# Weights multiplied ahead of the propagation, R one tile ahead, masked rows in a buffer of their own, two accumulators per parity in step 1

**Profile.** One profiled execution on the slowest core, in us unless ns is written; L12 is line 12 of the kernel. 1 busy time (PEld: TensorE's weight loads), 2 busy tenths in 40 slices (PEclk: granted clock), 3 DMA queues, 4 the chain that ended last, 5 costly groups with the idle time before them and its releaser, 6 DMA issues.

```text
span 4006.9 us, 47324 instructions
## 1 busy us (share of the span) xinstructions
PE 3014.4 (75%) x13650; PEld 1511.8 (38%) x13650; DVE 2670.6 (67%) x5183; ACT 1946.2 (49%) x3106; POOL 551.6 (14%) x787
## 2 busy tenths in 40 slices
PE   4579977999999999955376667677767676776676
PEld 3334434444444444432132333333323332333333
DVE  4476677667666766742877677677767776776671
ACT  3334433444445445423365545654665565456541
POOL 3300101011011111100012210111121101111111
PEclk9689998999999999978687888888888888888888
DMA  4211221122212212214010100110100011001100
GB/s 161 78 45 66 77 75 51 68 75 80 82 62 79 83 61 79 85 40 161 7 44 26 35 26 26 43 35 26 39 33 32 26 43 35 26 26 43 35 25 28
DMA packets 101760, 217.32 MB, mean 54 GB/s; under 512 B 25524, under 2 KB 42164, under 8 KB 94897
## 3 DMA queue, kind: packets, MB, share of 16 engines
q1 hardware_dynamic: 101552, 215.44, 15.8%
HBM read 136.17 MB, written 79.23 MB: 54 GB/s over the span
## 4 chain that ended last, share of the span: by engine, by line
issue 48%; PE 33%; POOLq 6%; DVE 4%; POOL 3%; ACT 2%; another core or an unknown queue 1%; DMA 1%; SPq 1%; DVEq 0%; ACTq 0%
PE pZ L1017 4%; PE pT L1062 4%; PE pA L1079 4%; PE pA L1080 4%; PE pA L1081 4%; PE pR L1081 3%; PE pR L1079 3%; PE pR L1080 3%; PE pL L1052 2%; POOL xah L410 2%; PE pT L1071 2%; POOLq L427 1%; POOLq L423 1%; POOLq L429 1%
## 5 line engine op out<-in xcount | busy, mean ns | idle before, releaser
L736 DVE SCALAR_TENSOR_TENSOR masked<-E,cols 128x3327 bf16<-128x3327 f32 x212 | 793.7, 3744 | 16.0 <-issue 0.5
L546 ACT ACTIVATE ring<-pT 128x512 f16<-128x512 f32 (+1 forms) x546 | 307.3, 567 | 912.4 <-PE pT L1062 903.5
L1079 PE MATMUL pA<-XA,ring 128*128 128x512 f16 x1352 | 527.4, 390 | 0.0
L1080 PE MATMUL pA<-XA,ring 128*128 128x512 f16 x1352 | 524.3, 388 | 0.0
L1081 PE MATMUL pA<-XA,ring 128*128 128x512 f16 x1352 | 523.0, 387 | 0.0
L1052 PE MATMUL pL<-K,qs 128*128 128x512 bf16 (+1 forms) x1092 | 295.6, 415 | 225.9 <-DVE E L723 181.2
L723 DVE TENSOR_SCALAR_CACHE_REDUCE E<-pL 128x512 f32<-128x512 f32 (+1 forms) x364 | 229.1, 653 | 353.9 <-PE pL L1052 346.2
L1071 PE MATMUL pT<-ring,minus_eye 128*128 128x512 f16 (+1 forms) x546 | 212.9, 390 | 294.0 <-ACT ring L546 294.0
L1062 PE MATMUL pT<-ident,E 128*128 128x128 f32 x1352 | 220.6, 293 | 261.1 <-DVE cols L945 189.9
L1017 PE MATMUL pZ<-U,xT 128*128 128x512 f32 x832 | 395.4, 620 | 18.7 <-ACT xT L450 18.7
L552 ACT ACTIVATE ring<-pT 128x512 f16<-128x512 f32 (+1 forms) x546 | 307.9, 564 | 71.3 <-PE pT L1071 71.3
(11 more groups left out here) (179 smaller groups left out, 4658.2 us busy)
## 6 DMA issues: line engine op xcount, KB each, us to landing
AD<-rt_dram SPq DMA_DIRECT2D x26, 1664.0 KB, 6.7
AD<-in_adj_dram SPq DMA_DIRECT2D x25, 1663.5 KB
rt_dram<-ring SPq DMA_DIRECT2D x156, 256.0 KB, 2.0
zt<-h_plus_z SPq DMA_DIRECT2D x52, 256.0 KB, 2.7
h_plus_z<-XN SPq DMA_DIRECT2D x26, 256.0 KB, 2.1
xa_next<-xah SPq DMA_DIRECT2D x26, 256.0 KB, 2.1
h_plus_z<-zt SPq DMA_DIRECT2D x26, 256.0 KB, 2.0
XA<-xa_next SPq DMA_DIRECT2D x2, 3328.0 KB, 20.8
```

Of the source, the lines that this page charges most:

```text
L546: nc.scalar.activation(ring[slot][:, 0:m, 0:P], pT[bank][:, 0:m, :], ACT.Copy).then_inc(hi_made, 1)
L736: nc.vector.scalar_tensor_tensor(out=choice[:, 0:N], in0=E[par][:, 0:N], scalar=c["t"], in1=E[par][:, 0:N], op0=ALU.is_gt, op1=ALU.mult, a ...
L1079: nc.tensor.matmul(acc[:, :], whi, xhi, start=(b == 0), stop=False)
L1080: nc.tensor.matmul(acc[:, :], whi, xlo, start=False, stop=False)
```

**Timings so far.**

| what | before |
|---|---|
| median of 3 runs | 4008.07 us |
| profiled execution, its own time | 4008.7 us |
| its span in the profile | 4006.9 us |
| mean granted TensorE clock | 0.89 of full speed |
| TensorE busy (matmul) | 3014.4 us, 75% |
| VectorE busy | 2670.6 us, 67% |
| ScalarE busy | 1946.2 us, 49% |
| GpSimd busy | 551.6 us, 14% |

**Reference program.**

```python
def _adj_from_feats(Xa, W1, W2, W3):          # D_ATTN = 64
    logits = (Xa @ W1) @ W2 @ (Xa @ W3).T
    ...                                       # keep the top-p part of each row
    return jax.nn.softmax(masked, axis=1)

R = S / jnp.clip(S.sum(axis=1, keepdims=True), 1e-12)     # S = adj + eye
Xf, Xa = (X, X)                                           # X = relu(layernorm(x))
for s in range(2):
    A = _adj_from_feats(Xa, W1, W2, W3)
    Xf = R @ Xf
    Xa = A @ Xa
    Z = Z + (Xf @ U1s[s] + Xa @ U2s[s])                   # each U is 512 x 512
Y = X + Z
return x + layernorm(Y) * gamma + beta
```

**Change tried.** By associativity the last step's weights are multiplied ahead. `R(R X) U1_1 + (R X) U1_0` becomes `R T` plus Z rows, with `T = R (X U1_1) + X U1_0`. Phase 0 makes `P = X U1_1` and `q0 = X U1_0`, with a scale from the weights' norms. `A1 (A0 X) U2_1` becomes `A1 B` with `B = (A0 X) U2_1`, made in step 0 beside `(A0 X) U2_0`. Step 1 then has no products with U and turns no new rows.

In step 0 the groups of A(i) and R(i+1) form one sequence of 14 groups; R(0) is multiplied ahead of the loop, while VectorE searches for tile 0. The logits of tile i+2 come in parts of two chunks. In step 1 the masked row goes to its own buffer `EM`; the logits of tile i+2 are made at the start of tile i, between the turned groups. All 7 groups have a slot of their own (`wide_ring`), R(i+1) is multiplied behind A(i), and A and R have an accumulator for each parity. The U buffers, `XN`, `xT` and `unread` are reused for these. The core of the diff:

```diff
-    xa_next = nc.dram_tensor("xa_next", [T, P, 2 * D], f16).ap()
+    q0_dram = nc.dram_tensor("q0_dram", [T, P, D], f32).ap()
+    b_next = nc.dram_tensor("b_next", [T, P, 2 * D], f16).ap()
+    t_next = nc.dram_tensor("t_next", [T, P, 2 * D], f16).ap()
...
+        EM = U[:, 0:NP]
...
+        acc_A, acc_R = [pA[:, :], pB], [pR[:, :], pZ[:, :]]
...
             def phase0(i, j, par):
+                if has(i, 1):
+                    turn_h(i + 1, 1 - par)
                 pe.wait_ge(xT_made, i + 1)
                 query_key(i, par)
+                pe.wait_ge(p_lo, i + 1)
+                times(pP[par], stage[par][0], Ua, p_made)
+                pe.wait_ge(q0_taken, i + 1)
+                times(pQ[par], stage[par][0], Ub, q0_made)
+                query_W2(i, par)
...
+            for q in range(NG):
+                turn(q, q % 2, q, AD)
+                if q >= 1:
+                    take_hi(q - 1, (q - 1) % RING, (q - 1) % 2, q - 1)
+                if q >= 2:
+                    product(q - 2, (q - 2) % RING, q - 2, pR[:, :], XB)
+                if q in (1, 3):
...
+                    logits(0, q // 2, 0, q // 2)
+
+            def step0(i, j, par):
+                of_chunks = {7: (0, 1), 9: (2, 3), 10: (4, 5), 12: (6,)}
+                for m in range(PERIOD if has(i, 1) else NG + 2):
+                    n, slot, bank = group(i, par, m)
+                    if m == 0:
+                        pe.wait_ge(mask_made, i + 1)
+                    if m == NG and has(i, 1):
+                        pe.wait_ge(adj_scaled, 2 * (i + 2))
+                    if m < NG:
+                        turn(n, bank, m, E[par])
+                    elif has(i, 1):
+                        turn(n, bank, m - NG, AD)
...
+                    if 2 <= m < NG + 2:
+                        product(n, slot, m - 2, pA[:, :], XA)
+                    else:
+                        product(n, slot, (m - 2) % NG, pR[:, :], XB)
+                    if m in of_chunks and has(i, 2):
+                        logits(0, i + 2, j + 1, par, of_chunks[m])
+                    if m == 9:
+                        turn_Xa(i)
+                    if m == 10:
+                        times_U2_0(i)
+                    if m == 11:
+                        query_W2(T + i)
+                    if m == 12:
+                        times_U2_1(i)
...
+            multiply_R(0, 0)
+            multiply_R(1, 1)
...
+            def step1(i, j, par):
+                if has(i, 2):
+                    logits(1, i + 2, j + 1, par, (0, 1))
+                pe.wait_ge(mask_made, T + i + 1)
+                for q in range(NG + 1):
+                    if q < NG:
+                        if q == 0 and not is_tile(i, 0):
+                            pe.wait_ge(lo_left1, i * NG)
+                        if q >= 2:
+                            pe.wait_ge(lo_left1, i * NG + q - 1)
+                        turn_blocks(q % 2, q, EM, turned1)
+                    if q >= 1:
+                        pe.wait_ge(hi_made1, i * NG + q)
+                        subtract_hi((q - 1) % 2, wide_ring[q - 1], q - 1, hi_taken1)
+                    if has(i, 2) and q + 2 < NCH:
+                        logits(1, i + 2, j + 1, par, (q + 2,))
+                if not isinstance(i, int) or i >= 2:
+                    pe.wait_ge(z_summed, i - 1)
+                for q in range(NG):
+                    pe.wait_ge(lo_left1, i * NG + q + 1)
+                    last = products(acc_A[par], lambda b: (wide_ring[q][:, b % GB, 0:P], wide_ring[q][:, b % GB, P:2 * P]), XA, q)
+                last.then_inc(A_done, 1)
+                if not is_tile(i, 0) and has(i, 1):
+                    pe.wait_ge(z_summed, i)
+                    multiply_R(i + 1, 1 - par)
...
             def step1(i, j, par):
+                if has(i, 2):
+                    take_logits(1, i + 2, par)
+                if not is_tile(i, 0):
+                    sum_Z(i - 1, j if par else j - 1, 1 - par)
...
+                def between(k):
+                    if k == "threshold":
+                        dve.wait_ge(turned1, (i + 1) * NG)
+
+                if has(i, 1):
                     search(1, i + 1, 1 - par, between, LEVELS)
```

More of the change, by code:

```diff
@@ L136, in build_top_p_gnn @@
         OWN = 2
+        q0_stage = [E[i][:, 2 * D:3 * D] for i in range(2)]
+        ones = E[1][:, 3 * D:3 * D + P]
         halving = sb("halving", [P, ALL_PASSES], f32)
@@ L202, in build_top_p_gnn, with tiles, is_tile, has @@
         x_chunks = (range(0, 4), range(4, 2 * J1 + 2), range(2 * J1 + 2, T - 1))
[L204 to L218, removed]
+        full = (T - 1) * P
+        def tiles(engine, body):
+            body(0, 0, 0)
+            body(1, 0, 1)
+            with engine.Fori(1, PAIRS - 1) as j:
+                body(j * 2, j, 0)
+                body(j * 2 + 1, j, 1)
+            body(T - 2, PAIRS - 1, 0)
+            body(T - 1, PAIRS - 1, 1)
+        def is_tile(i, k):
+            return isinstance(i, int) and i == k
+        def has(i, ahead):
+            return not isinstance(i, int) or i + ahead < T
+        def row_block(dram, i):
+            return dram[bass.ds(i, 1), :, :].rearrange("o p d -> (o p) d")
+        PERIOD = 2 * NG
+        assert PERIOD % 2 == 0 and 2 * PERIOD % RING == 0 and NG + 4 <= PERIOD
+        def group(i, par, m):
+            k = par * PERIOD + NG + m
+            return i * PERIOD + NG + m, k % RING, k % 2
+        def is_store(k, slot):
+            return k % PERIOD < NG and k % RING == slot
+        def stores_per_pair(slot):
+            return sum(is_store(k, slot) for k in range(2 * PERIOD))
+        def stored_by(j, par, m, slot):
+            return j * stores_per_pair(slot) + sum(is_store(k, slot) for k in range(par * PERIOD + NG + m - RING + 1))
         @block.sync
         def _(sp):
-            full = (T - 1) * P
             def load_w():
@@ L266, in load_q @@
                              q_dram[s, bass.ds(i, 1), :, :].rearrange("o r c -> (o r) c")).then_inc(q_in[par], 16)
[L268 to L276, removed]
-                else:
[L278 to L309, removed]
-                else:
-                    sp.wait_ge(y_done, i + 2)
-                    if last:
-                        sp.dma_start(out[full:N, :], x_rows[0:TAIL, :]).then_inc(out_stored, 16)
-                    else:
-                        sp.dma_start(out[bass.ds(i * P, P), :], x_rows[:, :]).then_inc(out_stored, 16)
@@ new lines, in step0 @@
+            def step0(i, j, par):
+                if has(i, 2):
+                    sp.wait_ge(logits_made, (i + 1) * NCH)
+                    load_q(0, i + 2, par)
+                if has(i, 1):
+                    sp.wait_ge(turned, group(i, par, 0)[0])
+                    load_adj(i + 1)
+                n, slot, _ = group(i, par, -1)
+                store_RT(i, n, NG - 1, slot)
+                if not is_tile(i, 0):
+                    rows_of_step0(i - 1)
+                sp.wait_ge(z_stored, 16 * (i + 1))
+                sp.dma_start(zt[0][:, :], row_block(h_plus_z, i)).then_inc(z_in, 16)
+                sp.wait_ge(t_lo, i + 1)
+                sp.dma_start(row_block(t_next, i), t_rows).then_inc(t_stored, 16)
+                if has(i, 1):
+                    sp.dma_start(q0, row_block(q0_dram, i + 1)).then_inc(q0_in, 16)
+                    for q in range(NG - 1):
+                        n, slot, _ = group(i, par, NG + q)
+                        store_RT(i + 1, n, q, slot)
@@ new lines, in _, with load_RT @@
+            tiles(sp, step0)
+            sp.wait_ge(used, group(T - 1, 1, 0)[0] + RING)
+            sp.wait_ge(t_stored, 16 * (T + 1))
+            for half in range(2):
+                a, b = half * T // 2, (half + 1) * T // 2
+                sp.dma_start(XB[:, a:b, :], t_next[a:b, :, :].rearrange("t p d -> p t d")).then_inc(xb_in, 16)
+            for slot in range(RING):
+                sp.wait_ge(slot_stored[slot], 16 * (PAIRS * stores_per_pair(slot) + 1))
+            def load_RT(r):
+                sp.dma_start(RT, rt_dram[bass.ds(r, 1), :, :, :].rearrange("o p b c -> (o p) b c")).then_inc(rt_in, 16)
@@ new lines, in _ @@
+            load_RT(0)
+            sp.wait_ge(used, group(T - 1, 1, NG)[0] + RING)
+            sp.wait_ge(b_stored, 16 * T)
+            rows_of_step0(T - 1)
+            sp.wait_ge(qk_stored[0], 64 * (PAIRS + 1 + T))
+            load_k(1)
+            load_q(1, 0, 0)
+            load_q(1, 1, 1)
+            sp.wait_ge(b_stored, 16 * (T + 1))
+            for half in range(2):
+                a, b = half * T // 2, (half + 1) * T // 2
+                sp.dma_start(XA[:, a:b, :], b_next[a:b, :, :].rearrange("t p d -> p t d")).then_inc(xa_in, 16)
@@ L352, in _ @@
+            tiles(sp, step1)
+            for i in (T - 2, T - 1):
+                store_out(i)
+                sp.wait_ge(out_stored, 16 * (i + 1))
+                if i == T - 2:
+                    load_x(T - 1)
         @block.gpsimd
```

(224 more changed lines are left out.)

659 lines of the change are left out of this document (314 added, 345 removed).

**Estimate beforehand.** The prediction took VectorE's chain to bound step 1, and TensorE to bound phase 0 and step 0. From 4008 us it took 290, added 160 and took 50: 3828 us, given as 3830, 8 times in 10 between 3735 and 3915.

**Effect.** The edit cost 4.8% of the run time.

The kernel after took 4193.19 us, the median of 4 runs (4190.67 to 4197.30), beside 4006.02 us of the kernel before on the same chips. The ratio is 1.0477 (95% interval 1.0462 to 1.0493): slower by 4.8%, where 3830 us, a gain, had been forecast.

What follows compares the result with a forecast made beforehand.

Steps and rivals of the forecast that it cites:

- forecast 160 us more: Phase 0: part of the moved products with U fits into idle TensorE time, the rest adds 160 us.
- 10.5 us a tile instead of some 4.4, TensorE becomes the limit there: Phase 0: with half the U products moved in, TensorE limits and a tile takes 10.5 us, hence 160 us more.
- forecast 50 us less: Step 0 and the passage to step 1: together they were given a gain of 50 us.
- bound by TensorE, and its work hardly changes: Step 0: TensorE sets the pace and its work loses only one turning of rows.
- The forecast's own rival: Step 0 loses 130 us, 5 a tile; step 1 gives only 150; ends near 4150 us. Chance of slower by over 0.2%: 0.09.
- TensorE's 88%: Step 0 of the kernel before: TensorE's busy share in its first 800 us, taken as the sign that it binds.
- R(0) fits under the first search: Start of step 0: multiplying R(0) was to fit within the first tile's search; no separate size given.
- forecast 290 us less with the end: Step 1: over 25 periods, with a shorter last tile, about 290 us were to be given back.
- the 3 us that the forecast allowed for logits between turned groups and the second sum: Step 1: 3 us a tile added to VectorE's chain of about 65.5 us, giving 68.5 us a tile.

**Why the prediction was wrong.**

**The main cause of the outcome is that in phase 0 and in step 0 the new order made rings of waits between TensorE, ScalarE and VectorE.** In a ring each engine waits for another, round in a circle. A new order of work on VectorE, with the chunks' places on TensorE, and no work taken out, brought the kernel from 4193.2 to 3862.0 us, from 4.8% slower to 3.4% faster than before. With the order of phase 0 changed alone it took 4031.5 us, 162 us less; 150 of these came ahead of the first mask of step 0. The ring of step 0 has two links, and they have to be undone together. In the kernel after, a tile of step 0 took 64.8 us; with the reciprocal of R's row sums early 63.2, with the chunks of logits and the row maximum early 67.3, with both 56.5 us (there phase 0 was mended too, which alone left step 0 at 64.8 us).

**Phase 0 (forecast 160 us more, measured 290).** The step that failed was "10.5 us a tile instead of some 4.4, TensorE becomes the limit there". TensorE did not become the limit: it was 69% busy, at a granted clock of 0.81, and a tile took 16.4 us. The work was sized right. Once VectorE made the next normalized rows (h) ahead of the low part of `P = X U1_1`, TensorE was 93% busy at the full clock, a tile took 9.6 us (4.5 in the kernel before), and the first mask of step 0 came 139.7 us later than before, against the 160 forecast. What was missed is the order of waits in a stream. On ScalarE the high part of P stood behind the last product of the next tile; VectorE's low part needs that high part, and VectorE had it ahead of the rows that TensorE needs to begin a tile. The prediction counted the work of these lines and not their order. The ring could also be cut on ScalarE; that was not tried.

The Trainium skill bears on this ("TensorE: Matmul & The Clock Gate", section "Architectural detail: the array is 16× 32×32, not 1× 128×128"): it says that ScalarE's and VectorE's queues are strictly first in, first out. The trace agrees: in the chain of phase 0 the statistics and the rows of h, whose own inputs were there, stand behind the low part of P.

**The clock.** The gaps also cost time behind them. After a gap of 5.2 us in phase 0 the granted clock was 0.50, or 1.2 GHz, and the first four products with U took 3.59 us; late in the tile, at a clock of 1.00, eight took 3.60 us. With the gaps gone phase 0 had the full clock. That is why undoing a wait of 5.2 us gave back 6.8 us a tile.

**Step 0 and the passage to step 1 (forecast 50 us less, measured 102 more).** The step that failed was "bound by TensorE, and its work hardly changes". The work did hardly change: in regular tiles TensorE was busy for 56.6 of 59.2 us in the kernel before, and for 55.5 of 56.5 us once the ring was undone. But in the new order its work alone did not set the pace. The forecast's own rival, 5 us a tile lost in the new sequence, is what came: 64.8 us a tile after 59.2. The first link is the reciprocal, which came 9.3 us after its sums, behind the fourth pass of the search; behind it is the second, two banks of logits that VectorE emptied only after the window, a later part of the search. With both gone a tile took 56.5 us, below the 59.2 us of before. The forecast went by TensorE's 88% in the kernel before; that share says nothing of what a new order does. That R(0) fits under the first search was nearly right: from phase 0's last product to the first mask the kernel before took 70.0 us, the kernel after 76.1.

**Step 1 (forecast 290 us less with the end, measured 204).** The mechanism was right: no wait for ScalarE's levels or for products with U remains on VectorE, and TensorE waits 22.6 us a tile for the mask. The size was off: 71.2 us a tile, not 68.5. The term that was too small is the 3 us that the forecast allowed for logits between turned groups and the second sum. The logits alone cost 3.5 us more (5.4 after 1.9 us), and 2.3 us more went at the branch described below, which the forecast did not have. No run was made to change these.

**The total.** The forecast sum, 3828 us, had no rings in it, and the kernel with both undone took 3862 us. That these lie so near is partly luck: beside the kernel before, that kernel needed 140 us more up to the first mask (160 forecast), 74 less in step 0 and the passage (50), and 214 less in step 1 with the end (290). The range of 3735 to 3915 us held the work and left out the order.

**What to carry to other kernels.**

When a change puts new work into an engine's in-order stream, take each wait in the new order and follow it: what must have ended, and does that need something that stands behind this very wait, or behind the end of the tile on another engine? If so the tile's time is the sum around the ring, not the largest of the engines' shares: in phase 0 a tile took 16.4 us, of which TensorE was busy for 11.3. A ring may have links in series: undoing one moves the wait and shows almost nothing (with phase 0 mended, the early reciprocal gave 15 us where both links together gave 169, from 4031.5 to 3862.0 us), so look for the new wait in the trace before giving up the idea. What another engine needs first belongs first in the stream, even where the moved instruction takes 0.2 us.

**What the runs showed of the hardware that was not expected.**

The read of a flag and the branch behind it cost VectorE unlike times for the same instructions. In step 1 of the kernel after, the gap between the flag's reduction and the first instruction behind the branch was 3.68 us, with nothing to wait for that the profile shows; the same place of the kernel before showed 1.36 us.

```profile
2713.06 0.14 DVE L987 TENSOR_REDUCE flag_i<-cols 1x1 int32<-1x4 f32 x1
2716.89 0.16 DVE L1036 TENSOR_TENSOR cols<-cols 128x1 f32<-128x1 f32 x1 [3.68 <-issue]
```

Over the 26 tiles of step 1 the gap's mean was 3.5 us in the kernel after and 1.4 in the kernel before. But the long gap is not new: in most of step 0 of the kernel before, the gap behind the flag was near 1.3 us in one tile and near 3.8 us in the next. And with the order of phase 0 changed, which lengthens VectorE's program ahead of step 1, step 1's gap fell to 1.37 us in every second tile and stayed near 3.65 in the others. That kernel's step 1 took 15 us less with the same instructions.

The Trainium skill ("Runtime: NRT & Kernel Launch", section "Instruction fetch mechanics") says that a taken branch whose target is not among the instructions at hand makes the sequencer fetch it by a transfer first. The trace agrees in so far as the gap stands right at the branch; that a fetch fills it was not tried, and why the gap is long in one tile and short in another stays open.

The other surprise was that an earlier order can cost time: taking logits earlier, with the reciprocal left where it was, made a tile of step 0 2.5 us longer (67.3 after 64.8 us).
